# Pairwise bilinear interaction tower: a quarter of the units with batch on partitions and their sums on ScalarE, four units to a reduction, field copies on VectorE

**Profile.** How to read it: one execution, slowest core, us unless ns; L and a number is a source line. 1 busy time by engine, 2 the same in 40 slices (tenths; PEclk the granted TensorE clock), 3 DMA queues, 4 the chain that set the end, 5 groups by cost and what they waited for, 6 DMA issues and landing times.

```text
span 486.1 us, 8241 instructions
## 1 busy us (share of the span) xinstructions
PE 429.2 (88%) x3552; PEld 273.3 (56%) x3552; DVE 306.3 (63%) x321; ACT 35.3 (7%) x69; POOL 242.0 (50%) x260
## 2 busy tenths in 40 slices
PE   0225999999999999999999999999999999999976
PEld 0114665555566765555566766555566766555545
DVE  0114687777777367777776367777776367777730
ACT  1000000000011100000011100000011100000002
POOL 5777777777777777736077776506074000000000
PEclk9999899999999999999999999999999999999999
DMA  5787851111111111101011111001011000000000
GB/s 126 165 173 172 197 159 28 27 27 28 27 27 28 28 26 29 29 16 24 2 26 28 28 27 29 18 6 23 2 26 21 1 2 1 1 0 1 1 1 0
DMA packets 13620, 19.20 MB, mean 39 GB/s; under 512 B 5584, under 2 KB 6928, under 8 KB 13584
## 3 DMA queue, kind: packets, MB, share of 16 engines
q1 hardware_dynamic: 5392, 10.27, 9.1%
q0 software_dynamic: 8192, 8.40, 8.8%
HBM read 18.65 MB, written 0.00 MB: 38 GB/s over the span
## 4 chain that ended last, share of the span: by engine, by line
PE 69%; issue 12%; DVE 9%; POOL 6%; DMA 2%; ACT 1%; DVEq 0%
PE bil L390 35%; PE z_ps L412 24%; DVE prod L333 8%; POOL gathered L252 6%; PE side_ps L426 5%; PE side_ps L432 2%; PE bil L426 1%; DMA gathered<-in_tbl,ids_sb 1%; PE bil L359 1%; PE bil L432 1%; PE side_ps L438 1%; DMA ids_sb<-in_ids 0%; ACT emb L272 0%; DVE inner L329 0%; DVE inner L327 0%
## 5 line engine op out<-in xcount | busy, mean ns | idle before, releaser
L333 DVE TENSOR_TENSOR prod<-bil,emb 128x1024 f32<-128x1024 f32 x224 | 259.8, 1216 | 129.6 <-PE bil L390 127.6
L252 POOL DMA_INDIRECT gathered<-in_tbl,ids_sb x256 | 241.8, 944 | 129.3 <-issue 75.6
L390 PE MATMUL bil<-emb,k_sb 64*128 64x256 f32 x2048 | 257.4, 395 | 15.2 <-DVE prod L333 10.3
L390 PEld LDWEIGHTS bil<-emb,k_sb 64*128 64x128 f32 x2048 | 191.8, 191 | 79.3 <-DVE prod L333 32.7
L412 PE MATMUL z_ps<-prod,sel_sb 128*32 128x512 f32 x960 | 116.5, 595 | 2.3 <-DVE prod L333 2.3
L412 PEld LDWEIGHTS z_ps<-prod,sel_sb 128*32 128x32 f32 x960 | 30.0, 110 | 70.8 <-issue 59.7
L359 PE MATMUL bil<-ident_sb,gathered 64*128 64x64 f32 x256 | 15.2, 241 | 34.7 <-DMA gathered<-in_tbl,ids_sb 34.3
L272 ACT ACTIVATE emb<-bil 128x512 f32<-128x512 f32 x32 | 19.1, 596 | 287.7 <-PE bil L359 287.7
L325 DVE TENSOR_TENSOR prod<-bil,emb 128x512 f32<-128x512 f32 x32 | 21.8, 682 | 27.9 <-PE bil L390 27.9
L359 PEld LDWEIGHTS bil<-ident_sb,gathered 64*128 64x128 f32 x256 | 12.6, 147 | 44.8 <-issue 26.4
L412 PE MATMUL z_ps<-inner,sel_sb 128*32 128x512 f32 x64 | 29.1, 602 | 0.0
(11 more groups left out here) (17 smaller groups left out, 23.1 us busy)
## 6 DMA issues: line engine op xcount, KB each, us to landing
k_sb<-in_k_blocks SPq DMA_DIRECT2D x24, 256.0 KB, 5.1
gathered<-in_tbl,ids_sb POOLq DMA_INDIRECT x256, 2.5
k_sb<-in_k_blocks SPq DMA_DIRECT2D x8, 192.0 KB, 6.3
inner<-in_dense_rows SPq DMA_DIRECT2D x64, 1.0 KB
w_sb<-in_w SPq DMA_DIRECT2D x1, 1024.0 KB
k_sb<-in_k_blocks SPq DMA_DIRECT2D x8, 64.0 KB, 4.9
w_sb<-in_w SPq DMA_DIRECT2D x1, 512.0 KB
ids_sb<-in_ids SPq DMA_DIRECT2D x1, 128.0 KB, 2.2
```

The lines of the kernel that those rows point to most:

```text
L252: pool.indirect_dma_start(gathered[:, n % GATHER_RING, t, f * EMBED:(f + 1) * EMBED], None, tables[field], bass.IndirectOffsetOnAxis(ap=id ...
L333: dve.tensor_tensor(out, x_y[:, :, :], both.to_broadcast([P, 2, BANK]), ALU.mult)\
L390: last = pe.matmul(out[:, s, i * w:(i + 1) * w], k_sb[rows, n, :], e[rows, j, :], start=True, stop=True)
```

**Old kernel.**

| | us |
|---|---|
| median of 3 executions (488.17 to 489.5) | 488.19 |
| the profiled execution | 487.89 |
| its span | 486.1 |
| PE busy | 429.2 |
| DVE busy | 306.3 |
| POOL busy | 242.0 |
| ACT busy | 35.3 |

**Task.**

```
e = stack([tbl_f[ids[:, f]] for f in 0..31], axis=1)        # (1024, 32, 64)
ROW, COL = triu_indices(32, k=1)
z = einsum('bne,hne,bnh->bn', e[:, ROW], kernel, e[:, COL])  # (1024, 496)
h = concatenate([z, dense_ctx], axis=1)                      # (1024, 512)
h = maximum(h @ W_top1 + b_top1, 0)                          # 512
h = maximum(h @ W_top2 + b_top2, 0)                          # 256
y = h @ W_top3                                               # (1024, 1)
```

**Change tried.**

- `UNITS` now has three kinds. "inner" and "fields" are as before; eight pairs of field units of a chunk are replaced by 16 "batch" units, so that a chunk has 64 units as before, 48 of them summed by PE. They stand spread among the field units of quads 2 to 7 (chunk positions 5, 7, 10, 13, 17, 21, 26, 31, 37, 40, 43, 46, 50, 53, 57, 60).
- A batch unit is two matmuls: stationary is one field's `emb` for 128 rows of the batch, moving are four K blocks, 512 columns. The result has the batch on partitions. DVE multiplies it with the rows of `gathered`, and ACT sums each of the 16 stretches of 64 in a row with an accumulating copy (`sum_rows`) into `z_rows`. At a chunk's end PE turns `z_rows` by 16 matmuls against the identity into the rows of `z_ps` left free (`turn`).
- A reduction is four units, three units late; the `prod` ring has 8 buffers; `rows_prod` has 3.
- `gathered` holds two whole chunks. The gathers of a chunk wait for the multiplies of the chunk two back, no longer for single transposes.
- DVE does the copies of transposed quads, and the transposes stand four units ahead.
- The head's pieces stand behind the second to fifth reduction of the next chunk.

```diff
+BATCH_PAIRS = [0, 0, 1, 1, 1, 1, 2, 2]
 def unit_list():
     units = []
     for k in range(QUADS):
+        own = [n for n in range(NPART) if PARTS[n][0] == k]
+        units.append(("inner", own[0], 0))
+        couples = [(x, m) for x in range(0, k - 1, 2) for m in range(2)][:BATCH_PAIRS[k]]
+        firsts = [own[1 + m * k + x] for x, m in couples]
+        batch = [("batch", n, t) for n in firsts for t in range(CT)]
+        fields = [("fields", n, 0) for n in own[1:] if n not in firsts and n - 1 not in firsts]
...
-BIL_RING, PROD_RING, IN_RING, GATHER_RING = 3, 12, 4, 6
-BATCH_UNITS = 8
+BIL_RING, PROD_RING, ROWS_RING, IN_RING = 3, 8, 3, 4
+BATCH_UNITS = 4
...
-REDUCE_LAG = 2
+REDUCE_LAG = 3
+SUM_LAG = 2
...
-    return max(first - 3, q * NU + FIRST_OF[k - 1] + 1) if k else max(first - 3, 0)
+    return max(first - 4, q * NU + FIRST_OF[k - 1] + 1) if k else max(first - 4, 0)
...
-PIECE_UNITS = [5, 9, 13, 17]
+HEAD_AT = {reduce_unit((q + 1) * BATCHES + i + 1): (q, i) for q in range(CHUNKS - 1) for i in range(len(PIECES))}
...
 (POOL)
-                if n >= GATHER_RING:
-                    pool.wait_ge(quad_transposed, n - GATHER_RING + 1)
+                if q >= 2 and k == 0:
+                    pool.wait_ge(unit_multiplied, (q - 1) * NU)
...
 (ACT)
+            def sum_rows(u):
+                q, (_, part, t) = u // NU, UNITS[u % NU]
+                v = batched_before(u)
+                act.wait_ge(unit_multiplied, u + 1)
...
+                for x in range(16):
+                    row = rows_prod[:, v % ROWS_RING, x, :]
+                    last = act.activation(row, row, ACT.Copy, accum_out=z_rows[:, t, half, col + x:col + x + 1])
+                last.then_inc(rows_summed, 1)
...
             for u in range(NUNIT):
-                for n in TRANSPOSED_AT[u]:
-                    keep_quad(n)
+                if u >= SUM_LAG and UNITS[(u - SUM_LAG) % NU][0] == "batch":
+                    sum_rows(u - SUM_LAG)
+                if u in REDUCED_AT:
+                    q, b = divmod(REDUCED_AT[u], BATCHES)
+                    if b in (GROUP_BATCHES - 1, BATCHES - 1):
+                        copy_z(q, b // GROUP_BATCHES)
...
 (DVE)
+                if kind == "batch":
+                    v = batched_before(u)
+                    if v >= ROWS_RING:
+                        dve.wait_ge(rows_summed, v - ROWS_RING + 1)
+                    row = gathered[:, q % 2, t, 2 * c * EMBED:(2 * c + 8) * EMBED].unsqueeze(1)
+                    dve.tensor_tensor(rows_prod[:, v % ROWS_RING, :, :].rearrange("p (j x) h -> p j (x h)", j=2),
+                                      x_y[:, :, :], row.to_broadcast([P, 2, BANK]), ALU.mult).then_inc(unit_multiplied, 1)
...
+            for u in range(NUNIT):
+                for n in TRANSPOSED_AT[u]:
+                    keep_quad(n)
+                multiply(u)
...
 (PE)
+                if kind == "batch":
+                    for s in range(2):
+                        rows = slice(s * EMBED, (s + 1) * EMBED)
+                        last = pe.matmul(out[:, s, :], e[rows, m, t * P:(t + 1) * P],
+                                         k_sb[rows, 2 * part:2 * part + 4, :].rearrange("p n h -> p (n h)"),
+                                         start=True, stop=True)
+                    last.then_inc(unit_done, 1)
+                    return
...
+            def turn(q):
+                pe.wait_ge(rows_summed, (q + 1) * NB)
+                for t in range(CT):
+                    for half in range(2):
+                        at = half * CHUNK + t * P
+                        for c in range(4):
+                            rows = slice(32 * c, 32 * (c + 1))
+                            last = pe.matmul(z_ps[rows, at:at + P], z_rows[:, t, half, rows], ident_sb[:, :],
+                                             start=False, stop=t == CT - 1 and half == 1, tile_position=(0, 32 * c))
+                last.then_inc(turned, 1)
```

More of the change, by code:

```diff
@@ L15 @@
 HIDDEN1, HIDDEN2 = 512, 256
[L16 to L19, removed]
+CHUNK = 256
+CHUNKS = BATCH // CHUNK
+CT = CHUNK // P
 TILES = BATCH // P
@@ L73 @@
 NBLK = len(BLOCKS)
+LEFT = (128 - 2 * NS) // 2
 def slot_row(slot):
@@ L78, in slot_row, with batch_place @@
     return slot // 64, 32 * (s % 4) + 2 * (s // 4)
+def batch_place(first):
+    at = FIRST_PARTS.index(first)
+    return at // 4, 32 * (at % 4) + 32 - LEFT
 def z_row(b, side):
[L83 to L86, removed]
+    s, n = divmod(b, 2 * NPART)
+    part, i = divmod(n, 2)
+    for first in (part, part - 1):
+        if first in FIRST_PARTS:
+            half, row = batch_place(first)
+            return 2 + half, row + 8 * s + 4 * (part - first) + 2 * i + side
+    u = [v for v in range(NU) if UNITS[v][:2] in (("inner", part), ("fields", part))][0]
+    a = summed_before(u)
+    if UNITS[u][0] == "fields":
+        bank, row = slot_row(2 * a + s)
         return 2 * bank + i, row + side
     if i == 1 and side != s:
-        bank, row = slot_row(2 * u + 1)
+        bank, row = slot_row(2 * a + 1)
         return 2 * bank, row + side
-    bank, row = slot_row(2 * u)
+    bank, row = slot_row(2 * a)
     return 2 * bank + (s if i == 0 else 0), row + (side if i == 0 else s)
@@ L185, in interaction_tower, with inner_batch @@
         block = ctx.enter_context(nc.Block())
[L187 to L193, removed]
+        def inner_batch(n):
             q, k = divmod(n, QUADS)
-            return q * NU + FIRST_OF[k]
+            return summed_before(q * NU + FIRST_OF[k]) // BATCH_UNITS
         @block.sync
@@ L301, in _ @@
                     keep_head(*HEAD_AT[u], side_ps)
[L302 to L305, removed]
+            for u in range(NUNIT - SUM_LAG, NUNIT):
+                if UNITS[u % NU][0] == "batch":
+                    sum_rows(u)
+            copy_z(CHUNKS - 1, 1)
             for i in range(len(PIECES)):
@@ L400, in reduce_batch @@
+                for a in range(b * BATCH_UNITS, (b + 1) * BATCH_UNITS):
+                    u = unit_at(a)
+                    q, (kind, part, _) = u // NU, UNITS[u % NU]
                     for i in range(2):
-                        slot = 2 * (u % NU) + i
-                        _, row = slot_row(slot)
+                        bank, row = slot_row(2 * (a % NS) + i)
                         col, r = row // 32, row % 32
-                        moving = prod[:, u % PROD_RING, i, 0:2 * WIDTHS[q]]
@@ new lines, in reduce_batch @@
+                        last = pe.matmul(z_ps[32 * col:32 * (col + 1), :], sel_sb[:, 30 - r:62 - r], moving,
+                                         start=r == 0, stop=bank == 0 and r == 30, tile_position=(0, 32 * col))
+                last.then_inc(batch_reduced, 1)
+                if (b + 1) % BATCHES == 0:
+                    turn(b // BATCHES)
+            def turn(q):
+                pe.wait_ge(rows_summed, (q + 1) * NB)
+                for t in range(CT):
+                    for half in range(2):
[5 more added lines that the diff above has]
+                last.then_inc(turned, 1)
```

257 lines of the change are left out of this document (138 added, 119 removed).

**Predicted.** PE and DVE bound it together: the 16-matmul selector burst outlasts three banks. Savings of 10.6, 20.2, 8.6 and 0.5 us by stretch, 39.9 less 2.0 for delays, gave 38: 450 us, range 438 to 472.

**Outcome.** Change in run time: -3.6%.

The changed kernel takes 470.76 us (median of 4, 470.26 to 472.81) against 488.26 (median of 4): ratio 0.964, 95% interval 0.961 to 0.968. It is 17.5 us faster; 38 were forecast. The profiled execution's span is 468.4 us.

What follows compares the result with a forecast made beforehand.

Steps and rivals of the forecast that it cites:

- The likeliest case: Whole kernel: ScalarE keeps up at 0.25 us a sum; 38 us saved, 450 us, own range 441 to 459; chance 0.55.
- A: Rival on ScalarE: sums of 0.33 to 0.39 us nearly fill it; 465 to 480, say 470 us; chance 0.14.
- C: Rival on DVE: all copies and inner units count, changeovers cost 0.25 more; 105.4 a chunk, 475 us; chance 0.15.
- plain cycles: A chunk's 64 units between reductions: cycles of 5.52, 6.41 or 7.54 us for four, five or six units; 81.7 us.
- head: PE's head work in each chunk: three pieces of 3.65 us and one of 0.99; 11.9 us.
- turn: PE's 16 matmuls turning the batch units' sums at a chunk's end; 1.2 us a chunk.
- quads and inner units: Per chunk: 3.6 us for quads' transposes and copies, plus 0.7 for two inner units that count.
- It costs 0.25 where PE is behind, 0.6 where DVE is: 0.45 x 8 = 3.6: Eight quads a chunk, copies moved to DVE: each priced at 0.45 us of engine time; 3.6 us.
- 4.15 + 1.13(C - 3): Time to the next reduction after C units when DVE's multiplies, 1.13 us each, set it; 6.41 us for five.
- B: Rival: ScalarE is the bound above 0.40 us a sum, kernel slower; 542 us at 0.45; chance 0.08.
- D: Rival: PE never waits; 95.3 us a chunk, 433 us in all; chance 0.05.
- E: Rival: row groups of the batch units' matmuls don't overlap, 55 us more; 505 us; chance 0.03.

Runs made afterwards that it cites:

- e2: Changed kernel with each quad's transposes moved right behind a reduction, from the second chunk on (first chunk: quads 4 to 7 only); 446.8 us.
- e4: Kernel before with reductions of four units, three units late, no batch units, copies still on ScalarE; 480.8 us.
- e3: Changed kernel with the copies of transposed quads moved from VectorE back to ScalarE, ahead of the sum due; 468.8 us.
- e7: Kernel before, reductions of eight units kept, with only the quads moved directly behind a reduction; 479.0 us.

**Why the prediction was wrong.**

The likeliest case, ScalarE keeping up, came true, and its time did not: 470.8 is outside that case's own 441 to 459. That it lies inside the stated 438 to 472 is luck, since that range was widened for A and C, and neither happened. By chunk, prediction and trace:

| term | forecast | measured |
|---|---|---|
| plain cycles | 81.7 | 82.8 (5.52 + 6 x 6.51 + 5 x 7.64) |
| head | 11.9 | 11.9 |
| turn | 1.2 | 0.9 |
| quads and inner units | 4.3 | 9.7 (the rest of 105.33) |
| sum | 99.1 | 105.33 |

The 5.52 is e2's shortest cycle, 6.63 less 0.24 for its quad and 0.87 for its turn. Of the 9.7, inner units are 0.7, as forecast; the quads are 9.1, where the forecast had 3.6.

**The step that failed** is "It costs 0.25 where PE is behind, 0.6 where DVE is: 0.45 x 8 = 3.6". It priced a quad by the time that it takes on either engine. But the quad is also a use of the ring, and PE looks three uses back, whatever they are. With a quad among the last three uses before a reduction, PE has one multiply fewer ahead of it, and the reduction starts one multiply later: 1.13 us (7.64 to 8.77 after unit 55), 1.0 in e4 (5.51 to 6.51), where DVE copies nothing. By cycles of the changed kernel, quads 0, 4 and 6 cost 1.12 to 1.14 each, quad 3, beside an inner unit, 1.33, quad 5, one use further from the reduction, 0.87, quads 1 and 2 together 3.23, and quad 7, behind a reduction, 0.25. My own formula, 4.15 + 1.13(C - 3), gives the 1.13 if the quad is counted in C; I counted units. Moved to where the banks are empty, it costs 0.24 (e2). Worse, quad 1 stands directly ahead of its inner unit, which needs the copy at once. In the old kernel ACT had little else to do; on DVE the copy is behind two multiplies and an inner unit. I had said of the copy that "on DVE it is not" free, and did not ask who waits for it; the wait went from 0.82 to 2.69 us. The inner unit itself was right where it falls beside a reduction (units 16 and 36 cost nothing); the two others that I let count cost 0.34 and, beside quad 4's slot, 0.33.

**By stretches.** Unit 5 of the second chunk ends at 145.1 (the next unit's first load) instead of 136.4, 8.7 us late; 6.2 of it are a chunk's excess, and the rest falls before the first chunk's reduction at 52.77, for from there to the same one of the second chunk it is 93.38, a chunk without its head. Further, two chunks lose 6.2 each, and the last stretch takes 93.2 us to its reduction (448.99) instead of 91.7; there the forecast had counted the last chunk's unit 5 a second time (1.3 us). Together this is 22.6, less the 2.0 that I had allowed: 20.6 of the 20.8 us between 450 and 470.8.

**Right:** the reduction of four units (1.86, forecast 1.87), the batch unit (the next unit's matmuls start 0.85 us after its own, forecast 0.865; the row groups overlap), 0.24 us a sum against 0.25, no wait of PE or DVE for ScalarE's sums, the gathers in time from the second chunk on. ScalarE's accumulator output is a second instruction, 187 ns long, and a pair comes every 0.24 us, so that it is hidden behind the next sum. VectorE: DVE Perf Modes in the Trainium skill ("Two Vector instructions with no wait between them") has the second instruction for VectorE; the trace shows the same for ScalarE. One copy of 64 elements from SBUF takes 241 ns, 17 above the 224 worked out from the PSUM rows. By Perfetto Trace Analysis in the Trainium skill ("Optimizing Scalar/DVE Operations"), an estimate of the difference was 42.

**The rivals.** A, B, D and E did not happen (no wait for ScalarE's sums; PE waits; no slow batch unit). C had the chunk right to 0.1 us (105.4) by luck: the changeovers cost nothing extra (a reduction 1.86), six of the eight inner units cost nothing, and the copies off DVE are worth some 2 us in all (e3). I gave it 475 and a chance of 0.15, with no picture of where a quad stands in the ring.

**What to carry to other kernels.**

Count a shared ring in uses, not in time: a short tenant takes as much of the producer's lookahead as a long one, so place it where the ring is empty anyway, here right behind a burst that lets the consumer catch up. When a copy moves to a busier engine, ask first who needs it next and how many instructions stand in front of it. Before an operation is moved to another engine, its order is the cheaper thing to try: seven numbers were worth 24 us in the changed kernel, and the order alone 9.9 in the kernel before (e7).

**What the runs showed of the hardware.**

- A ScalarE copy of 128x64 float32 from SBUF with an accumulator output is two instructions, 241 and 187 ns, and a row of them runs at 0.24 us a pair.
- 16 float32 matmuls against the identity of 128 columns, four column groups beside each other, add 0.88 us behind a reduction (2.73 less 1.85).
- A change from selector matmuls back to row groups costs some 0.14 us, an estimate: a reduction of four rounds, 0.43 apart, holds PE for 1.86.
- Two float32 matmuls of 64 rows by 512 columns in different row groups hold PE for 0.85 us (in the changed kernel the first starts at 206.03, the next unit's at 206.88), where four of 256 columns take 0.865: half the number of weight loads saves nearly nothing.
